# Attention maxima computed 22 tiles ahead and turned by VectorE instead of TensorE, in a fused five-layer kernel

**Profiler page.** How to read it: one execution, slowest core, us unless ns; L and a number is a source line. 1 busy time by engine, 2 the same in 40 slices (tenths; PEclk the granted TensorE clock), 3 DMA queues, 4 the chain that set the end, 5 groups by cost and what they waited for, 6 DMA issues and landing times. The chain is left out here.

```text
span 1529.5 us, 30090 instructions
## 1 busy us (share of the span) xinstructions
PE 1320.7 (86%) x8000; PEld 776.9 (51%) x8001; DVE 1072.2 (70%) x1991; ACT 905.6 (59%) x2045; POOL 317.7 (21%) x335
## 2 busy tenths in 40 slices
PE   3767999999999999999998468979996479879993
PEld 2532333333333333333333355559996356579993
DVE  4639899999999999999972476745553766535554
ACT  5631788888888888888876454425453533335551
POOL 1250000000000000000000115744443007734442
PEclk9885999999999999999999688989998679989997
DMA  6964232322333333222210001122222101122225
GB/s 219 342 163 135 82 95 66 99 87 91 102 96 95 96 103 103 82 76 94 80 52 4 16 1 37 51 58 63 59 61 87 47 2 51 52 63 60 60 56 174
DMA packets 77638, 128.54 MB, mean 84 GB/s; under 512 B 17002, under 2 KB 54512, under 8 KB 75912
## 3 DMA queue, kind: packets, MB, share of 16 engines
q1 hardware_dynamic: 68864, 110.76, 24.0%
q0 software_dynamic: 8704, 16.93, 3.4%
HBM read 65.75 MB, written 62.40 MB: 84 GB/s over the span
## 5 line engine op out<-in xcount | busy, mean ns | idle before, releaser
L923 DVE TENSOR_REDUCE attend_maxima<-attend_s 128x1 f32<-128x1024 f32 x512 | 601.8, 1220 | 67.0 <-PE attend_s L817 64.2
L988 ACT ACTIVATE attend_weights<-attend_st 128x512 f32<-128x512 f32 x1024 | 531.9, 599 | 130.7 <-PE attend_st L842 127.7
L842 PE MATMUL attend_st<-mix_q,mix_k 64*128 64x512 f32 x1024 | 370.6, 448 | 3.3 <-ACT attend_weights L988 2.1
L842 PEld LDWEIGHTS attend_st<-mix_q,mix_k 64*128 64x128 f32 x1024 | 169.2, 185 | 326.6 <-ACT attend_weights L988 295.9
L817 PE MATMUL attend_s<-mix_k,mix_q 64*128 64x512 f32 x1024 | 311.6, 465 | 21.5 <-DVE attend_maxima L923 10.8
L854 PE MATMUL attend_pv<-attend_weights,attend_v 128*32 128x512 f32 x2048 | 274.2, 607 | 1.7
L1589 POOL DMA_INDIRECT results<-moe_y,moe_index x144 | 141.5, 982 | 186.9 <-DVE moe_y L1367 182.9
L1350 DVE TENSOR_TENSOR moe_hidden<-moe_silu,moe_up 128x352 f32<-128x352 f32 x144 | 75.1, 521 | 125.1 <-ACT moe_silu L1555 121.8
L1555 ACT ACTIVATE moe_silu<-moe_gate 128x352 f32<-128x352 f32 x144 | 66.8, 464 | 148.8 <-PE moe_up L1460 148.8
L817 PEld LDWEIGHTS attend_s<-mix_k,mix_q 64*128 64x128 f32 x1024 | 127.1, 191 | 53.1 <-DVE attend_maxima L923 31.9
L798 POOL COPY attend_v<-mix_values 128x256 f32 (+1 forms) x16 | 6.4, 400 | 608.7 <-PE attend_pv L854 608.4
(11 more groups left out here) (218 smaller groups left out, 1809.4 us busy)
## 6 DMA issues: line engine op xcount, KB each, us to landing
regions<-filler SPq DMA_DIRECT2D x58, 585.0 KB, 4.7
mix_q<-query_halves SPq DMA_DIRECT2D x64, 256.0 KB
moe_rows<-regions SPq DMA_DIRECT2D x144, 65.0 KB, 1.8
mix_q<-query_halves SPq DMA_DIRECT2D x128, 64.0 KB
mix_pairs<-results SPq DMA_DIRECT2D x8, 1024.0 KB, 8.5
query_halves<-mix_q_parts SPq DMA_DIRECT2D x16, 256.0 KB, 6.4
mix_k<-key_halves SPq DMA_DIRECT2D x64, 64.0 KB
attended_sums<-attend_o_sb SPq DMA_DIRECT2D x128, 18.0 KB
```

The lines of the kernel that those rows point to most:

```text
L842: pe.matmul(st_ps[m % BANKS][:, :], k2[n % 2][rows, kt * P:(kt + 1) * P], q2[n % 2][rows, half, g, :], start=True, stop=True).then_inc(s[" ...
L923: dve.reduce_max(maxima[:, half, r % 2, r // 2, t:t + 1], s1_ps[m % 2][:, :], AX.X)\
L988: act.activation(weights[kt % 2][:, r, :], st_ps[(kt * 4 + r) % BANKS][:, :], ACT.Exp, scale=SCALE)\
```

**Old kernel.**

- time, median of 3 (lowest to highest): 1530.41 us (1529.36 to 1531.56)
- the profiled execution: time, span: 1531.36 us, 1529.5 us
- PE busy, DVE busy, ACT busy (share of the span): 1320.7 us (86%), 1072.2 us (70%), 905.6 us (59%)
- first-pass maxima, L923: x512, mean 1220 ns
- exponentials, L988: x1024, mean 599 ns
- second-pass scores, L842; first-pass tiles, L817; values, L854: x1024, x1024 and x2048 matmuls
- mean granted TensorE clock: 0.927 of full speed

**Computes.**

```python
def _L0_attn_ref(x, w_q, w_k, w_v, w_o):      # D_MODEL 128, N_HEAD 16, N_KV_HEAD 4, HEAD_DIM 8
    q = (x @ w_q).reshape(B, S, 16, 8).transpose(0, 2, 1, 3)
    k = (x @ w_k).reshape(B, S, 4, 8).transpose(0, 2, 1, 3)
    v = (x @ w_v).reshape(B, S, 4, 8).transpose(0, 2, 1, 3)
    q, k = _apply_rope(q), _apply_rope(k)
    k, v = jnp.repeat(k, 4, axis=1), jnp.repeat(v, 4, axis=1)
    scores = jnp.einsum('bhqd,bhkd->bhqk', q, k) * scale
    attn = jax.nn.softmax(scores, axis=-1)
    out = jnp.einsum('bhqk,bhkd->bhqd', attn, v)
    return out.transpose(0, 2, 1, 3).reshape(B, S, D_MODEL) @ w_o
...
x = x + _L0_attn_ref(_layernorm(x, axis=-1), L0_attn_w_q, L0_attn_w_k, L0_attn_w_v, L0_attn_w_o)
```

**Change tried.** The first pass runs 22 tiles ahead of the second instead of 32. The prologue computes 22 tiles; tile numbers run on across halves and units, so each slot (two in a key step) computes the tile 22 slots later. The last tile of the following half falls in slot 9 of 16, and there VectorE, between two maxima, negates and splits the maxima and turns them itself: four 32x32 block transposes onto the same 32 rows `turned`. The transfers read `turned`, with the wait on `m_turned`. The TensorE transpose, the ScalarE copy and their waits are gone. The twelve widen and project operations, which stood in one place of each key step 1 to 12 of the last unit, are now spread over the 16 slots of its last half.

```diff
-        minus_m = k.sb("minus_m", [2 * G * HT, P], ctx=ctx)
+        turned = k.sb("turned", [2 * G * HT, P], ctx=ctx)
+    LEAD = 22
+    LAST = 2 * TILES - LEAD - 1
...
+        def ahead(i, n, half, slot):
+            tile = half * TILES + slot + LEAD
+            n += tile // (2 * TILES)
+            if exists(i, n):
+                return i, n, tile // TILES % 2, tile % TILES
...
             def put_maxima(i, n, half):
-                sp.wait_ge(s["m_copied"], nth(unit(i, n) * 2 + half + 1))
+                sp.wait_ge(s["m_turned"], nth(unit(i, n) * 2 + half + 1))
...
# TensorE
-            def turn_maxima(i, n, half):
-                h = unit(i, n) * 2 + half
-                pe.wait_ge(s["m_split"], nth(h + 1))
-                after(pe, s["m_copied"], h)
-                after(pe, s["o_copied"], h - 1)
-                pe.transpose(maxima_ps, minus[:, :, :].rearrange("p a m -> p (a m)"), k.ident[:, :])\
-                  .then_inc(s["m_turned"], 1)
...
-                if kt == 0 and exists(*following(i, n, half)[:2]):
-                    pe.wait_ge(s["m_copied"], nth(u * 2 + half + 2))
-                elif kt == 0:
-                    pe.wait_ge(s["o_copied"], nth(u * 2 + half))
+                if kt == 0:
+                    after(pe, s["o_copied"], u * 2 + half)
...
-            def between(i, n, half, kt, tile):
-                step = half * KT + kt
-                if exists(i, n + 1):
-                    pass1(i, n + 1, half, 2 * kt + tile)
-                elif tile == 1 and 1 <= step <= 2 * attended.EARLY:
-                    if step % 2:
-                        widen(step // 2)
-                    else:
-                        project(step // 2 - 1)
+            def between(i, n, half, slot):
+                tile = ahead(i, n, half, slot)
+                if tile and slot == LAST + 1 and half == 0:
+                    pe.wait_ge(q1_in[(n + 1) % 2], nth((i + (n + 1) // 2 + 1) * (16 * units.LOADS1)))
+                if tile:
+                    pass1(*tile)
+                elif not exists(*following(i, n, half)[:2]):
+                    project_ahead(slot)
+
+            def project_ahead(slot):
+                ops = [(widen, 0)]
+                for c in range(attended.EARLY):
+                    ops += [(widen, c + 1), (project, c)] if c + 1 < attended.EARLY else [(project, c)]
+                for n, (op, c) in enumerate(ops):
+                    if slot == n * 2 * KT // len(ops):
+                        if n == 0:
+                            pe.wait_ge(s["s1_max"], nth(U * 32))
+                        op(c)
...
-                    if kt == 1 and exists(*following(i, n, half)[:2]):
-                        turn_maxima(*following(i, n, half))
...
# TensorE's prologue
-            for half in range(2):
-                for m in range(TILES):
-                    if half and m == 4:
-                        turn_maxima(0, 0, 0)
-                    if half or m > 1:
-                        pe.wait_ge(s["s1_max"], nth(half * TILES + m - 1))
-                    fill(0, half, m, s1_ps[m % 2])
+            for tile in range(LEAD):
+                if tile > 1:
+                    pe.wait_ge(s["s1_max"], nth(tile - 1))
+                fill(0, tile // TILES, tile % TILES, s1_ps[tile % 2])
...
# VectorE, after the negation and the split
+                dve.wait_ge(s["m_split"], nth(h + 1))
+                if half:
+                    dve.wait_ge(m_in[0], nth((unit(i, n) + 1) * MIN))
+                else:
+                    after(dve, m_in[1], unit(i, n) * MIN)
+                for b in range(BLOCKS):
+                    block = slice(b * 32, (b + 1) * 32)
+                    last = dve.transpose(turned[:, block], minus[block, :, :].rearrange("p a m -> p (a m)"))
+                last.then_inc(s["m_turned"], 1)
...
             def half_unit(i, n, half, before):
-                if exists(*following(i, n, half)[:2]):
-                    split_maxima(*following(i, n, half))
-                if exists(i, n + 1):
-                    for m in range(TILES):
-                        take_maximum(i, n + 1, half, m)
+                for slot in range(TILES):
+                    tile = ahead(i, n, half, slot)
+                    if tile:
+                        take_maximum(*tile)
+                    if slot == LAST and exists(*following(i, n, half)[:2]):
+                        turn_maxima(*following(i, n, half))
...
# ScalarE
-                act.activation(minus_m[:, :], maxima_ps, ACT.Copy).then_inc(s["m_copied"], 1)
```

More of the change, by code:

```diff
@@ L678, in attention_stage @@
     nc = k.nc
-    s = k.sems("s1_full s1_max st_full exp_done pv_done o_copied m_turned m_copied m_upper m_split "
+    s = k.sems("s1_full s1_max st_full exp_done pv_done o_copied m_turned m_upper m_split "
                "v_ready dens_set wide_ready cols_ready out_ready added inverted")
@@ L685, in attention_stage @@
     HT = KT // 2
-    MIN = 16 * 2 * PARTS
+    BLOCKS = P // 32
+    MIN = 16 * 2 * 2
     TILES = 2 * KT
@@ L699, in attention_stage @@
         pv_ps = k.ps("pv", [P, CH], ctx)
-        maxima_ps = pv_ps[0:2 * G * HT, 0:P]
         wide_ps, out_ps = ([s1_ps[j][:, c * CH:(c + 1) * CH] for c in range(2)] for j in range(2))
@@ L744, in put_maxima @@
                         row, first = side * SIDE + SPLIT + part, (part * 2 + side) * PAIRS * HT
-                        sp.dma_start(q2[n % 2][row:row + 1, half, :, :].bitcast(F32), minus_m[first:first + PAIRS * HT, :])\
+                        sp.dma_start(q2[n % 2][row:row + 1, half, :, :].bitcast(F32), turned[first:first + PAIRS * HT, :])\
                           .then_inc(m_in[half], 16)
@@ L886, in half_unit @@
                     pe.wait_ge(s["v_ready"], nth(u + 1))
-                    if exists(i, n + 1):
-                        pe.wait_ge(q1_in[(n + 1) % 2], nth((i + (n + 1) // 2 + 1) * (16 * units.LOADS1)))
-                    else:
-                        pe.wait_ge(s["s1_max"], nth(U * 32))
                 pe.wait_ge(m_in[half], nth((u + 1) * MIN))
@@ L893, in half_unit @@
                     scores(i, n, half, kt, 0)
-                    between(i, n, half, kt, 0)
+                    between(i, n, half, 2 * kt)
                     scores(i, n, half, kt, 1)
                     scores(i, n, half, kt, 2)
-                    between(i, n, half, kt, 1)
-                    if kt == 1 and exists(*following(i, n, half)[:2]):
-                        turn_maxima(*following(i, n, half))
+                    between(i, n, half, 2 * kt + 1)
                     scores(i, n, half, kt, 3)
@@ L924, in take_maximum, with turn_maxima @@
                    .then_inc(s["s1_max"], 1)
-            def split_maxima(i, n, half):
+            def turn_maxima(i, n, half):
                 h = unit(i, n) * 2 + half
@@ L935, in split_maxima @@
                                          ALU.mult, ALU.subtract).then_inc(s["m_split"], 1)
-            def half_unit(i, n, half, before):
-                if exists(*following(i, n, half)[:2]):
-                    split_maxima(*following(i, n, half))
-                if exists(i, n + 1):
-                    for m in range(TILES):
-                        take_maximum(i, n + 1, half, m)
[L944 to L948, removed]
+                dve.wait_ge(s["m_split"], nth(h + 1))
[7 more added lines that the diff above has]
+                last.then_inc(s["m_turned"], 1)
+            def half_unit(i, n, half, before):
+                for slot in range(TILES):
[4 more added lines that the diff above has]
+                        turn_maxima(*following(i, n, half))
+            for tile in range(LEAD):
+                take_maximum(0, 0, tile // TILES, tile % TILES)
+                if tile == TILES - 1:
+                    turn_maxima(0, 0, 0)
             run(dve, half_unit)
@@ L989, in half_unit @@
                            .then_inc(s["exp_done"], 1)
-                        if kt == 1 and r == 0 and exists(*following(i, n, half)[:2]):
-                            copy_maxima(*following(i, n, half))
                     if kt == 0 and before:
                         copy_sums(i, *before)
-            copy_maxima(0, 0, 0)
             run(act, half_unit)
```

**Estimate beforehand.** TensorE's program order, closed by ScalarE's exponentials and VectorE's maxima, was taken to set the pace at 2.60 us a key step. Terms -7 - 2.5 + 13 + 1 = +4.5 us gave 1535 us, range 1523 to 1547.

**After the run.** New time over old: 1.0063, so slower.

The changed kernel takes 1538.3 us (median of 20 runs, 1534.82 to 1555.83) against 1529.9 us before (20 runs, 1528.39 to 1532.67): ratio 1.0063, 95% interval 1.0047 to 1.0079 (the two medians alone give 1.0055). It is slower by about 0.6%, 8 to 10 us. The execution that was profiled is the slowest of the twenty (1555.83 us, span 1554.0 us), so its end must not be read as the usual one; why the runs lie 21 us apart, where those of before lie within 4.3 us, is part of the explanation.

What follows compares the result with a forecast made beforehand.

Steps and rivals of the forecast that it cites:

- The pause: VectorE's gap between maxima, with split and four block transposes, about 0.7 us; less slack, 0.45 us in 30 halves: +13 us.
- The turn taken off TensorE: At the first values of each half, TensorE's wait of some 0.08 us goes, 30 times: -2.5 us.
- The prologue: Ten tiles fewer, but first transfers of maxima land near 142 us; second pass starts about 7 us earlier: -7 us.
- The last unit: Half loses its widenings and projections; the last half gets twelve in eight steps, each about 1.1 us long: +1 us.
- The transfers after slot 9: Transfers of the turned maxima in each half have about 2 us to spare and should not be waited for.

**Why the prediction came out right in sum, with most of its terms too small.**

**The main cause.** The kernel got slower, 1538.3 against 1529.9 us (ratio 1.0063), because in each half unit (512 queries, eight key steps) VectorE's pause between two maxima grew: with negation, split, a wait for the split and four block transposes the next maximum begins 1.34 us after the last ended, where 0.24 us is usual. The two pairs of banks give TensorE less slack than that, its order is strict, and each half takes 21.61 us instead of 21.11 us, 15 us in 30 halves, more than the shorter prologue gave back. With the same transposes spread one by one over four slots (24 tiles ahead) the half took 20.97 us and the kernel 1520.8 us, 0.5% faster than before; with the transposes doubled the halves at full clock took 22.3 to 22.6 us, longer by the 0.84 us of four transposes; with the turn on VectorE alone and the old lead of 32 tiles they took 21.47 us. So the pause, and neither the shorter lead by itself nor the amount of VectorE's work, made the halves longer; the 0.14 us between 21.47 and 21.61 can be of the lead or of the place of the pause.

**The pause, forecast +13 us.** The mechanism was right, its size too small. The forecast had 0.12 us for a block transpose, from the spacing of VectorE's other small operations, a pause some 0.7 us long and 0.45 us lost per half. A block transpose takes 200 ns, four take 0.84 us (every one of 128 between 199 and 203 ns), the maximum is 1.1 us late, and the loss is 21.61 - 20.97 = 0.64 us a half, 19 us in all, against the halves with the transposes spread. That a new operation would cost what its neighbours do was the weak step; a 32x32 block is twice as wide as the 16 columns those had, and a different operation. The Trainium skill, page "VectorE: DVE Perf Modes", section on the TRN2 errata, gives 58 cycles plus the elements at 0.96 GHz for an operation between SBUF tiles, from which an estimate of 0.09 us for 32 elements follows, and says that the row is too low for a single operation, whose fixed part measured about 150 cycles; with that the estimate is 0.19 us. The trace agrees with the second, with 200 ns, and not with the first. The same page's rule for kernel authors calls VectorE's transpose the fastest for 32x32 blocks; no run here compares it with another way for one block, and in this kernel the question was who could spare the time: the kernel before had the turn in a TensorE matmul of 285 ns.

**The turn taken off TensorE, forecast -2.5 us.** Right in sign, and probably too small: halves of 20.97 us with the pause spread against 21.11 us before are 0.14 us each, 4 us in all, where 0.08 us was read from the late values. That kernel also has another lead, and no run takes the turn away alone, so these 4 us are not shown to be the turn's; what is measured is the sum of this term and the pause. The two together: forecast +10.5 us, measured +15 us.

**The prologue, forecast -7 us.** In the profiled execution it brought about -12.7 us (12.2 us gained by the end of the first half, with half a microsecond of pause in it). The limit was named rightly: the first transfers of maxima, not the ten tiles, set the start, TensorE waited 1.78 us for them, and the second pass began 8.6 us earlier (140.28 against 148.87 us). What was left out is the clock. Before, the second pass ran its first 11.6 us at a granted clock of 0.50, which is 1.2 GHz; after, only its first 3.5 us, and the first key steps took 2.67 us instead of 4.13 and 3.32 us. The Trainium skill, page "TensorE: Matmul & The Clock Gate", part 1, says that a gate chooses between 1.2 and 2.4 GHz by how busy TensorE has been; by that rule, the trace agrees as far as both levels appear and the rise follows the dense second pass; why it came sooner behind the start isn't settled by any run here. How much sooner differs from execution to execution: with the transposes doubled and with the added matmuls, behind the same prologue of 22 tiles, the clock rose 6.4 and 7.6 us after the start, and the gain at the end of the first half was 9.6 and 9.3 us. So -12.7 us is the largest of three executions, and some -10 to -13 us is what the record supports.

**The last unit, forecast +1 us.** Two effects were missed. At full clock the packing costs more: the last three halves, up to the start of the last values, take 67.04 us before and 69.6 us in the kernel with the transposes spread and the same packed end, 2.6 us more, since steps with two operations take 4.4 us. And the clock falls in many executions. The six slots without a tile, just ahead of the packed operations, leave TensorE 8.41 us of 10 busy; in the profiled execution the granted clock then went to 0.50 for 44 us, and the last three halves took 89.4 us instead of 69.6. With only these twelve operations moved, in the kernel before, the runs reached from 1532 to 1554 us. With the twelve at their old places, but the turn on VectorE, the clock of the profiled execution fell too, for 14 us, behind a wait of TensorE of 1.89 us. With two unread matmuls put into each empty slot the clock stayed at 1.00 in the profiled execution, five runs lay within 3.5 us and at mean granted clocks of 0.931 or more, where half of the twenty runs after the change lie below that, and the ratio to before fell from 1.0063 to 1.0036. The difference, 0.27% or 4 us, is an estimate of what the falling clock costs on average; the two intervals just overlap and the medians are only 0.6 us apart, so the 4 us are less sure than the change of the scatter. The packed operations by themselves did not bring the clock down in the one execution that was profiled with the slots filled. That the thin stretch does is the likelier reading and not shown: with eight slots empty and the transposes spread, the profiled execution stayed at 1.00.

**The transfers after slot 9, forecast not waited for.** Right: TensorE's matmuls waited for them in the prologue, for 1.78 us, and nowhere in the halves after.

**The sum.** Forecast -7 - 2.5 + 13 + 1 = +4.5 us. Measured -12.7 + 15 + 2.6 = +4.9 us at full clock, near the fastest of the twenty runs (1534.8 us), and some 4 us for the clock, +9 us, where the medians say +8.4 and the ratio +9.6 us. How these 4 us divide between a clock that rises later in the first half than in the profiled execution and one that falls in the last unit isn't shown. The direction and the nearness of the number held because the misses partly cancelled, not because the terms were well known: by these figures the prologue gained 5.7 us more than forecast, the halves lost 4.5 us more and the last unit, with the clock, some 5.6 us more. That is luck as much as reading.

**What to carry to other kernels.**

An engine with plenty of idle time in sum can still be late: compare the longest unbroken stretch of added work with the slack that the buffers give, and try the work in pieces shorter than that. The split and four transposes of 0.2 us in one piece cost 0.64 us a half more than with the transposes one by one. And where TensorE runs thin for some key steps ahead of dense ones, look at the granted clock and at the scatter of the runs, not at one profile; the slowest of these twenty executions would have said +26 us.

**What was not expected of the hardware.**

- A VectorE transpose of one 32x32 block of 4-byte numbers took 199 to 203 ns, somewhat more than the split's operation on 128x16 (174 ns), and four in a row 0.84 us, so they overlap hardly at all.
- TensorE's granted clock fell without a long stop of TensorE: behind 20 us with 4.0 to 4.5 us of 5 busy and no gap between matmuls over 0.52 us, and, with doubled transposes, behind waits of 0.83 and 0.40 us, for 3.4 us in about half of the halves, 1.2 us of time lost each time. It is not the same in each execution: the kernel with the transposes spread over four slots passed a thin stretch of the same kind at 1.00 in its profiled run.
- Matmuls that nothing reads, added to empty slots, took no time (key steps of 2.66 to 2.68 us with and without them), and the clock stayed at 1.00 behind them.
- A second pass that keeps TensorE busy ran its first 3.5 to 11.6 us at 1.2 GHz, 3.5 to 7.6 us behind a prologue of 22 tiles (three executions) and 9.7 to 11.6 us behind one of 32 (three).
